# Attention: exponentials from a second, transposed score product, with the row maximum carried in a spare row, two heads an instruction

## The diff under test

Heads go in pairs, 8 steps a sequence. A step issues the score products of a pair (two banks, one buffer) and, alternating with them, the exponent products of the pair three steps back. These are a second product, with the keys on the partitions: k_hi by q, plus k_one by q_max, where k_one is the low part of k in the high rows with a one in row 16 of the strip, and q_max is the high rows of q with the negated maximum in that row. The maxima of four heads are transposed by TensorE to get there. The exponential of a pair then is one instruction of 1024 columns without a bias, and its result is already transposed. The projections share one bank instead of two; the transposes of attention outputs take half the heads at once. GpSimd forms k_one, before and after its split of expert weights.

```diff
-        ps_s = [psum(f"ps_s{i}") for i in range(2)]
-        ps_pt = [psum(f"ps_pt{i}") for i in range(2)]
-        ps_p = [psum(f"ps_p{i}") for i in range(2)]
-        ps_o, ps_f = psum("ps_o"), psum("ps_f")
+        ps_s, ps_e = psum("ps_s", 2), psum("ps_e", 2)
+        ps_p, ps_n, ps_o, ps_f = psum("ps_p"), psum("ps_n"), psum("ps_o"), psum("ps_f")
...
+            def ones(b, p, i):
+                wait_apart(pool, started, k_split, ONE + BANKS * b + i + 1)
+                half = slice(HC // BANKS * i, HC // BANKS * (i + 1))
+                pool.tensor_scalar(k_one[p][:, half, :], k_lo[p][:, half, :].bitcast(F32), high_rows[:], max_row[:],
+                                   ALU.mult, ALU.add).then_inc(k_one_done, 1)
...
+            def run(b, p, e, i):
+                if not is_last(b):
+                    ones(b + 1, 1 - p, 0)
+                split(e, i)
+                if not is_last(b):
+                    ones(b + 1, 1 - p, 1)
+                if not (isinstance(b, int) and b >= SEQS - 2):
+                    root(b + 2)
...
+            def project_q(b, i):
+                if i == 0:
                     pe.wait_ge(x_split, ONE + b + 1)
+                else:
+                    pe.wait_ge(k_split, ONE + BANKS * b + 1)
+                project(0, i).then_inc(q_done, 1)
+            def project_k(b, i):
+                pe.wait_ge(q_split, ONE + BANKS * b + i + 1)
+                project(1, i).then_inc(k_done, 1)
...
+            def score(p, s, i, n):
+                c, rows = place(s, i)
+                t, part = divmod(n, 2)
+                key = (k_hi, k_lo)[part][p]
+                return pe.matmul(ps_s[:, 512 * i + T * t:512 * i + T * t + T], q[p][rows, c, P * t:P * t + P],
+                                 key[rows, c, :], start=(part == 0), stop=(part == 1))
+            def exponent(p, s, i, n):
+                c, rows = place(s, i)
+                t, part = divmod(n, 2)
+                key, query = ((k_hi[p], q[p]), (k_one[p], q_max))[part]
+                return pe.matmul(ps_e[:, 512 * i + T * t:512 * i + T * t + T], key[rows, c, P * t:P * t + P],
+                                 query[rows, c, :], start=(part == 0), stop=(part == 1))
+            def wait_scores(b, s):
+                pe.wait_ge(max_done, ONE + PAIRS * b + s)
...
+            def wait_exponents(b, s):
+                pe.wait_ge(q_max_done, ONE + QUADS * b + s // 2 + 1)
+                pe.wait_ge(exp_done, ONE + PAIRS * b + s)
...
+            def pairs(b, p, s):
...
+                wait_scores(b, s)
+                if before:
+                    wait_exponents(before[0], before[2])
+                for n in range(2 * ST):
+                    for i in range(2):
+                        last_s = score(p, s, i, n)
+                        if n == 2 * ST - 1 and i == 1:
+                            last_s.then_inc(s_done, 1)
+                        if before:
+                            last_e = exponent(before[1], before[2], i, n)
...
+            def turn_max(b, u):
+                pe.wait_ge(max_done, ONE + PAIRS * b + 2 * u + 2)
+                pe.wait_ge(q_max_done, ONE + QUADS * b + u)
                 for i in range(ST):
+                    last = pe.transpose(ps_n[:, P * i:P * i + P], nmax[u % 2][:, i].rearrange("p h e -> p (h e)"), ident)
+                last.then_inc(nt_done, 1)
-            def turn_probs(b, h):
-                pe.wait_ge(exp_done, ONE + ST * (HEADS * b + h + 1))
-                pe.wait_ge(pt_evac[h % 2], ONE + HEADS // 2 * b + h // 2)
-                for j in range(ST):
-                    for i in range(ST):
-                        last = pe.transpose(ps_pt[h % 2][:, T * j + P * i:T * j + P * i + P],
-                                            prob[h % 2][:, i, P * j:P * j + P], ident)
-                last.then_inc(pt_done, 1)
...
+            def run(b, p):                        # TensorE; "not first" and "not last" left out
+                turn_max(b - 1, QUADS - 1)
+                pairs(b, p, 0)
+                turn_half(b - 1, 0)
+                project_v(b)
+                pairs(b, p, 1)
+                weigh(b - 1, 1 - p, 2)
+                turn_x(b + 1)
+                turn_max(b, 0)
+                pairs(b, p, 2)
+                project_q(b + 1, 0)
+                pairs(b, p, 3)
+                weigh(b - 1, 1 - p, 3)
+                project_k(b + 1, 0)
+                turn_max(b, 1)
+                pairs(b, p, 4)
+                turn_half(b - 1, 1)
+                project_q(b + 1, 1)
+                pairs(b, p, 5)
+                weigh(b, p, 0)
+                turn_out(b - 1)
+                turn_max(b, 2)
+                pairs(b, p, 6)
+                project_k(b + 1, 1)
+                pairs(b, p, 7)
+                weigh(b, p, 1)
+                project_out(b - 1)
...
+            def row_max(b, s):
+                dve.wait_ge(s_done, ONE + PAIRS * b + s + 1)
+                m = 2 * (s % 2)
+                dve.tensor_reduce(nmax[s // 2 % 2][:, :, m:m + 2, DH].rearrange("p i h -> p h i"),
+                                  ps_s[:].rearrange("p (h i j) -> p h i j", h=2, i=ST), AX.X, ALU.max,
+                                  negate=True).then_inc(max_done, 1)
+            def with_max(b, p, u):
+                dve.wait_ge(nt_done, ONE + QUADS * b + u + 1)
+                dve.scalar_tensor_tensor(out=q_max[:, u, :], in0=q[p][:, u, :].bitcast(F32), scalar=high_rows[:],
+                                         in1=ps_n[:, 0:T], op0=ALU.mult, op1=ALU.add).then_inc(q_max_done, 1)
...
+            def run(b, p):                        # VectorE; "not first" and "not last" left out
+                with_max(b - 1, 1 - p, QUADS - 1)
+                row_max(b, 0)
+                normalise(b + 1)
+                divide(b - 1, 0)
+                row_max(b, 1)
+                statistics(b + 2)
+                with_max(b, p, 0)
+                x_rest(b + 1)
+                row_max(b, 2)
+                q_rest(b + 1, 1 - p, 0)
+                row_max(b, 3)
+                with_max(b, p, 1)
+                k_rest(b + 1, 1 - p, 0)
+                row_max(b, 4)
+                divide(b - 1, 1)
+                q_rest(b + 1, 1 - p, 1)
+                row_max(b, 5)
+                with_max(b, p, 2)
+                row_max(b, 6)
+                out_rest(b - 1)
+                k_rest(b + 1, 1 - p, 1)
+                row_max(b, 7)
+                residual(b - 1)
...
+            def exponentials(b, s):
+                act.wait_ge(e_done, ONE + PAIRS * b + s + 1)
+                if s % 2 == 0 and not (is_first(b) and s < 4):
+                    act.wait_ge(pv_done, ONE + QUADS * b + s // 2 - 1)
+                act.activation(probT[s % 4][:].rearrange("p h j i -> p (h j i)"), ps_e[:], ACT.Exp).then_inc(exp_done, 1)
-            def exponentials(b, h):
-                act.wait_ge(nmax_done, ONE + HEADS * b + h + 1)
-                for i in range(ST):
-                    act.activation(prob[h % 2][:, i, :], ps_s[h % 2][:, T * i:T * i + T], ACT.Exp,
-                                   bias=nmax[h % 2][:, i:i + 1]).then_inc(exp_done, 1)
```

More of the change, by code:

```diff
@@ L664, in attention @@
     BANKS = 2
-    PER_BANK = HC // BANKS
+    PAIRS = HEADS // 2
+    HALVES = 2
+    LATE = 3
     with ExitStack() as ctx:
@@ L668, in sb, with psum @@
             return ctx.enter_context(nc.sbuf_tensor(name, shape, dt))
-        def psum(name):
-            return ctx.enter_context(nc.psum_tensor(name, [P, 512], F32))
+        def psum(name, banks=1):
+            return ctx.enter_context(nc.psum_tensor(name, [P, 512 * banks], F32))
         sems = []
@@ L715, in attention @@
         xt_done, x_hi_done, x_split, v_done, v_evac = map(sem, ("xt_done", "ax_hi_done", "ax_split", "v_done", "v_evac"))
[L716 to L720, removed]
+        q_done, q_hi_done, q_split, k_done, k_hi_done, k_split, k_one_done = map(
+            sem, ("q_done", "q_hi_done", "q_split", "k_done", "k_hi_done", "k_split", "k_one_done"))
+        s_done, max_done, nt_done, q_max_done, e_done, exp_done, pv_done = map(
+            sem, ("s_done", "max_done", "nt_done", "q_max_done", "e_done", "exp_done", "pv_done"))
         ot_evac, to_done, rsum_done, norm_done = map(sem, ("ot_evac", "to_done", "rsum_done", "norm_done"))
@@ L733, in scale_of, with is_last, is_first @@
             return 1.0 / DH ** 0.5 if i == 0 else 1.0
[L735 to L738, removed]
         def over_sequences(eng, run):
[L742 to L746, removed]
+            run(0, 0)
+            with eng.Fori(0, SEQS // 2 - 2) as i:
+                run(2 * i + 1, 1)
+                run(2 * i + 2, 0)
+            for b in range(SEQS - 3, SEQS):
+                run(b, b % 2)
+        def is_last(b):
+            return isinstance(b, int) and b == SEQS - 1
+        def is_first(b):
+            return isinstance(b, int) and b == 0
         @block.sync
@@ L796, in split @@
```

(238 more changed lines are left out.)

188 lines of the change are left out of this document (52 added, 136 removed).

## What the kernel has to compute

```python
def _L0_attn_ref(x, w_qkv, w_out):          # x: layernorm of h, (16, 256, 256)
    ...
    scale = DIM_HEAD ** (-0.5)              # DIM_HEAD = 16, NUM_HEADS = 16
    qkv = jnp.einsum('bte,fe->btf', x, w_qkv)
    ...
    scores = jnp.einsum('bihd,bjhd->bhij', q, k) * scale
    weights = jax.nn.softmax(scores, axis=-1)
    attn = jnp.einsum('bhij,bjhd->bhid', weights, v)
    concat = attn.transpose(0, 2, 1, 3).reshape(b, t, NUM_HEADS * DIM_HEAD)
    return jnp.einsum('btf,ef->bte', concat, w_out)
```

## Where the time went without the edit

| what | value |
|---|---|
| time, median of 3 runs | 2537.72 us (2536.84 to 2577.16) |
| span of the profiled execution | 2533.5 us |
| TensorE matmul busy | 2175.5 us (86%) |
| VectorE busy | 1493.2 us (59%) |
| ScalarE busy | 1123.8 us (44%) |
| GpSimd busy | 677.7 us (27%) |
| first to last score product | 1106.1 to 1803.2 us |

### Its profile

One profiled execution on the slowest core, in us unless ns is written; L12 is line 12 of the kernel. 1 busy time (PEld: TensorE's weight loads), 2 busy tenths in 40 slices (PEclk: granted clock), 3 DMA queues, 4 the chain that ended last, 5 costly groups with the idle time before them and its releaser, 6 DMA issues. The chain is left out here.

```text
span 2533.5 us, 47705 instructions
## 1 busy us (share of the span) xinstructions
PE 2175.5 (86%) x14772; PEld 1892.2 (75%) x14773; DVE 1493.2 (59%) x3101; ACT 1123.8 (44%) x2335; POOL 677.7 (27%) x641
## 2 busy tenths in 40 slices
PE   2999999999999999859898998989757999999940
PEld 2888889989998888747676776767556999999940
DVE  3666656666656667546667666666556444444434
ACT  1445445545544444435454454545311555555520
POOL 4532521151115334321212111122001222222237
PEclk8999999999999999958788887878756999999975
DMA  4100000001000000021211212121060324112124
GB/s 118 46 13 0 17 19 0 0 18 38 0 0 1 1 0 0 1 84 51 97 53 62 87 50 99 50 94 72 24 242 30 110 100 172 38 41 103 39 68 146
DMA packets 46164, 138.15 MB, mean 55 GB/s; under 512 B 7952, under 2 KB 30736, under 8 KB 41872
## 3 DMA queue, kind: packets, MB, share of 16 engines
q1 hardware_dynamic: 34576, 105.75, 11.4%
q0 software_dynamic: 11520, 31.47, 4.2%
HBM read 85.82 MB, written 51.38 MB: 54 GB/s over the span
## 5 line engine op out<-in xcount | busy, mean ns | idle before, releaser
L491 ACT ACTIVATE hT<-ps_h,b_all 128x512 f32<-128x512 f32 x256 | 177.4, 693 | 481.5 <-PE ps_h L258 480.8
L1128 ACT ACTIVATE prob<-ps_s,nmax 128x256 f32<-128x256 f32 x512 | 214.7, 471 | 337.4 <-DVE nmax L984 336.9
L271 PE MATMUL ps_y<-w_hi,hT_hi 128*128 128x256 f32 x1024 | 293.4, 287 | 0.0
L271 PE MATMUL ps_y<-w_lo,hT_hi 128*128 128x256 f32 x1024 | 289.5, 283 | 0.0
L271 PE MATMUL ps_y<-w_hi,hT_lo 128*128 128x256 f32 x1024 | 288.8, 282 | 0.0
L984 DVE TENSOR_REDUCE nmax<-ps_s 128x2 f32<-128x512 f32 x256 | 174.9, 688 | 163.9 <-PE ps_s L856 163.9
L538 POOL TENSOR_TENSOR rstd<-var_eps,neg_half 128x4 f32<-128x4 f32 x72 | 98.7, 1371 | 602.0 <-DVE var_eps L333 595.3
L258 PE MATMUL ps_h<-x2T_hi,w_hi 128*128 128x512 f32 x512 | 211.5, 413 | 24.3 <-DVE x2T_lo L384 13.2
L1655 PE MATMUL e_ps_y<-ring,e_h_hi 128*128 x1152 | 221.2, 287 | 3.8 <-DVE e_y L1707 3.3
L390 DVE TENSOR_TENSOR hT_lo<-hT,hT_hi 128x512 fp32r<-128x512 f32 x256 | 180.6, 706 | 61.5 <-ACT hT_hi L491 61.4
L258 PE MATMUL ps_h<-x2T_lo,w_hi 128*128 128x512 f32 x512 | 203.1, 397 | 1.7 <-issue 1.7
(11 more groups left out here) (244 smaller groups left out, 5457.7 us busy)
## 6 DMA issues: line engine op xcount, KB each, us to landing
parts_dram<-expert_parts SPq DMA_DIRECT2D x16, 2048.0 KB, 7.4
ring<-parts_dram SPq DMA_DIRECT2D x16, 2048.0 KB, 13.0
expert_raw<-in_e_w SPq DMA_DIRECT2D x16, 1024.0 KB, 9.4
y_dram<-e_y POOLq DMA_DIRECT2D x72, 128.0 KB
w_raw<-in_w SPq DMA_DIRECT2D x8, 1024.0 KB, 5.7
xn_dram<-r_xn SPq DMA_DIRECT2D x8, 512.0 KB, 2.9
out<-result SPq DMA_DIRECT2D x32, 128.0 KB, 1.7
xg<-xn_dram,index POOLq DMA_INDIRECT x72, 2.8
```

The costliest lines, as they stand in the source:

```text
L271: last = pe.matmul(out, a[:, c % HB, tok], b[:, c, :], start=(c == 0 and i == 0 and j % 2 == 0), stop=(c == FC - 1 and i == 2), skip_group ...
L491: act.activation(dst[:, c % HB, :], ps_h[c % HB][:], ACT.Gelu, bias=b1_all[:, ds(l, 1), c])\
L1128: act.activation(prob[h % 2][:, i, :], ps_s[h % 2][:, T * i:T * i + T], ACT.Exp, bias=nmax[h % 2][:, i:i + 1]).then_inc(exp_done, 1)
```

## Forecast, written ahead of the run

TensorE was taken to set the attention stage's pace, 43.6 us for each of 16 sequences. Terms -8.5 - 1.0 + 1.8 - 3.0 + 2.0 gave about -9 us a sequence, -140 us in all: 2395 us, range 2320 to 2475.

## Measured

Run time went down by 10.4%.

The changed kernel takes 2272.69 us (2267.86 to 2279.99) against 2537.28 us, a ratio of 0.8965 (95% interval 0.8938 to 0.8992).

The account below looks back on a forecast made before the run.

Parts of the forecast that it names:

- probability transposes off TensorE: Attention stage, per sequence: 16 groups of four transposes leave TensorE, 0.53 us each, saving 8.5 us.
- score and exponent products: Attention stage, per sequence: 16 score groups, 10.6 us, give way to 8 groups of 16 products, 9.6 us; net -1.0 us.
- transposes of the maxima: Attention stage, TensorE: transposing the maxima was forecast to add about 1.8 us a sequence.
- stall at the normalised input: Head of a sequence: normalisation moves away from GpSimd's split, saving 3 of TensorE's 4.2 us wait.
- new waits of TensorE: Attention stage: 2 us a sequence charged for products awaiting the previous maximum and one projection bank passing through ScalarE and VectorE.
- the price of that stall: TensorE's wait for the normalised input, 4.2 us a sequence, of which 3 us were counted as saved.
- the length of a group of products: Each of 8 groups of 16 products a sequence was taken as 1.2 us, with four row strips partly overlapping.
- TensorE set the pace before: Attention stage before the change: TensorE taken as the pacing engine, busy 617.75 of 698 us, 43.6 us a sequence.
- a score buffer without a second copy and a single bank for the projections: Attention stage: products wait for the previous maximum, the projection bank passes ScalarE and VectorE; 2 us a sequence together.

## Afterwards

### Why the prediction was wrong

The direction and the mechanisms were right; two terms of the sum were far too small. A group is the set of products that TensorE issues together in one of the eight steps of a sequence, 8 score and 8 exponent products; a strip is 32 of TensorE's 128 rows. Per sequence, forecast and measured:

| term | forecast | measured | from |
|---|---|---|---|
| probability transposes off TensorE | -8.5 us | -8.5 us | 16 times 0.53 us in the trace before; making them twice cost 6.4 us net |
| score and exponent products | -1.0 us | -5.2 us | 16 times 0.66 us before, 8 times 0.67 us after |
| transposes of the maxima | +1.8 us | +1.2 us | 4 times 0.31 us |
| stall at the normalised input | -3.0 us | -8.4 us | 134.5 us of stage over 16, split held back in the kernel before |
| new waits of TensorE | +2.0 us | +3.8 us | 60.4 us over 16 in the trace after, idle time alone |
| sum | -9 us | -17.1 us | the stage: -17.0 us |

That the sum meets the stage within 0.1 us is partly luck: the products and transposes are priced at full clock, and the new waits without the clock that they cost (behind each wait of 1.65 us TensorE ran at half clock for about 3 us). By stretches, from the kernel with the split held back to the changed one, TensorE's busy time fell from 559.8 to 374.7 us, 11.6 us a sequence where the table's products and transposes make 12.5, and its idle time rose from 4.2 to 60.4 us.

**The main cause of the gain, about half of it, is the end of TensorE's stall behind a collision of GpSimd and VectorE.** In the kernel before, GpSimd's split of expert weights into high and low parts began just as VectorE normalised the next sequence's input; two instructions of 0.4 us took 3.3 us each, and TensorE stood still for 62.2 us in the stage. With that split alone held back until the normalisation was done, and the attention as before, the kernel took 2400.97 us in place of 2537.1 us: 136.2 us less, where the whole change saves 264.2. The other half, about 128 us, is the new form of the attention. The Trainium skill, "SBUF — State Buffer", section "Who interferes with whom", says that VectorE and GpSimd share a pair of ports that one instruction holds to its end, and that `tensor_scalar` can need it; the trace agrees, 405 ns alone against 3307 ns beside the split.

**The step that failed was the price of that stall.** The forecast saw it, and saw that it would go, but priced it by TensorE's idle time, 3 of 4.2 us. The trace shows more: behind each of these waits the granted clock was 0.50 for about 10 us or more while TensorE worked, and a second wait of 1 us, for exponentials, followed. With the split held back the stage was 134 us shorter, 76 us of it idle time and 58 busy time: the same work, done faster (stage clock 0.84 to 0.97). So the term measured 8.4 us a sequence in place of 3. The trace of the kernel before already shows the clock of these stretches.

**The second step that failed was the length of a group of products.** 1.2 us was assumed for 16 products in four strips, as a value between serial (16 times 0.115 us) and overlapped; it is 0.67 us. The evidence it leaned on, 16 weighted sums in 1.07 us, was of another kind: those products use all 128 rows and 32 columns each, and by that number they overlap less than twofold. With all products forced into one strip (one head standing in for four, which leaves out the scores of the other three) the kernel took 2519.72 us, almost the 2535.2 us of the kernel before on that chip; with two strips 2324.83 us, with four 2272.69 us. So without the overlap the second score product would have eaten nearly all that the change won. The Trainium skill, "TensorE: Matmul & The Clock Gate", Part 3, says that products in different groups of 32 rows run side by side; the trace agrees, 0.47 us from first to last start against 1.90 us in one strip.

**What was right.** TensorE set the pace before: making the removed transposes twice cost 102.9 us, 0.40 us a head. It still does after, though it is busy for 86% of the stage only: with two strips a group takes 0.94 us from first to last start in place of 0.47, 60 us over 128 steps, and the time rose by 52 us. No run here frees VectorE or ScalarE alone, so what their shorter work is worth by itself isn't shown; the sum does without it.

**What was right in direction but too small.** New waits came, but mostly not where they were feared. The forecast charged 2 us a sequence for a score buffer without a second copy and a single bank for the projections; TensorE waited 3.8 us. The single score buffer costs 4.1 us in the whole stage, and the projections wait 16.0 us for their split input, how much of it for the shared bank isn't shown; half of the 60.4 us (30.3) is a wait for ScalarE's copy of the attention output, which now stands right behind the exponential at the head of a sequence. The forecast did not name it.

The order of the sequence also makes the collision cheap, so the move of the split was not the only way to end the stall. With the split put back beside the normalisation in the changed kernel, the normalising instructions averaged 2.1 us, but the kernel took 2299.89 us, only 27.2 us more: the transposes that need the result come several microseconds later, and TensorE waited 2.4 us for them in the whole stage in place of 62.2.

### What to carry to other kernels

An idle stretch of TensorE can cost more than its length, as 4.2 us here did: read the granted clock of the stretches behind it, and add the work done at half clock to the price of the wait. Where a VectorE instruction takes a multiple of its usual time, look for a GpSimd instruction with the same start and end; moving the one, or using its result later, can be worth as much as a new algorithm (136 and 128 us here). Short contractions of 32 rows may be placed in different strips and different banks, which here made 16 products as long as four; the strips were tried alone, the banks stayed the same in all runs.

### What the runs showed that was not expected

- The overlap of strips was the same in the two orders of issue tried: with four products in a row from each strip, the strips still started within 0.04 us and the last product 0.50 us after the first, and the time was that of the interleaved order (2277.99 and 2272.69 us, ratios 0.8983 and 0.8965, their intervals overlapping).
- The half clock can last far longer than the wait ahead of it: with all products in one strip, every second wait of 1.6 us was followed by over 20 us at 0.50 with TensorE recorded as busy, the ones between by less than 4 us. The stage's clock was 0.81, lower than the 0.94 of the changed kernel, although that one waits more (60.4 against 29.4 us idle). The cause stays open.
